# Context chunks of a key/value projection handled by quarters: own release, own load, and high parts alternately by VectorE and ScalarE

## The chip, the cores and the metric

The kernel runs on one core of a Trainium2 chip. The metric is the device time of one execution in microseconds, taken as the median of several runs; lower is better. The names used below: PE is TensorE, DVE is VectorE, ACT is ScalarE, POOL is GpSimd, and SP is SyncE, which only issues DMAs. PEld is the weight load of TensorE.

## What is computed

The reference is a small perceiver layer on `x` (4 x 128 x 512): a cross attention of 16 heads over a context of 2048 tokens, then a causal self attention, then three feed-forward blocks with low-rank corrections. Only the cross attention matters here:

```python
qh = split_heads(layernorm(x) @ Wq.T + bq)       # 4 x 128 queries
kh = split_heads(ctx @ Wk.T + bk)                # ctx: 4 x 2048 x 512
vh = split_heads(ctx @ Wv.T + bv)
attn = softmax(where(mask == 0, -inf, qh @ kh.T * SCALE))
x = x + (attn @ vh) @ Wo.T + bo
```

All inputs and outputs are float32. The kernel keeps that accuracy by splitting each operand of a product into a rounded high part (type fp32r) and a low part, the difference to the original, and multiplying three times: high by high, high by low, low by high.

## The kernel before, in words

**Items and steps.** The cross attention is cut into 8 items (`NI`): 4 batch entries by two halves of the heads, 8 heads each. An item has 32 steps (`NG`): 8 heads by 4 groups of 512 context tokens. All engines run the same loop over a step number n, from -35 to 255 (the last ones with a few more), and each has its own instruction list, written out in the order of that loop. The engines are held together by semaphores alone. Below, "step 11" means n mod 32 = 11 of an item.

**What PE does in a step.** In even steps the scores of half a head (`score`); then `transposes(n)`, four 128 x 128 transposes of the softmax weights; then two pieces of the key/value projection (`kv_part`); then `weighted(n - 2)`, the product of weights and values. `transposes(n)` needs the PSUM bank of step n - 2, so it waits for `ptlo` of step n - 2 (semaphore `pt_lo`). ACT makes the high part `pthi` of a transposed group (`weights_hi`, L925), DVE the low part `ptlo` (`weights_lo`, L1153).

**The projection runs one item ahead.** It has 16 tiles per item (`TILES`), each of 4 pieces, so a tile takes two steps; tile m runs in steps 2m - 35 and 2m - 34 (`tile_step(m)` is the second). Each tile works on one of 4 chunks of 512 context tokens. After a tile, ACT takes its high part (`large_part`, L871 and L905) and DVE its low part (`rest_part`, L1122 and L1128), both in odd steps, one step after the tile.

**Chunks.** There are 32 chunks, g = 0 to 31, and two buffers, g mod 2. A chunk is 4 quarters k of 128 x 512: `craw` as loaded, `chi` its high part, `clo` its low part. Chunk g takes the buffer of chunk g - 2, once PE has read that for the last time. The stations of a chunk are

1. SP: `ctx_load(g)` at `chunk_step(g)`, one step after the last tile that reads chunk g - 2: one wait on `kv_mm`, then four DMAs of 256 KB (L322).
2. At `chunk_step(g) + 2`: `ctx_hi(g)`, four casts in a row, of even chunks by DVE (L1052), of odd chunks by ACT (L889). In the DVE's list the four stand after `rest_part` and ahead of `weights_lo(n)`; in the ACT's list they come last in the step.
3. POOL in the same step: `ctx_lo(g)`, four subtractions (L494), each after its cast.
4. PE: each first use of a quarter waits for its `clo`.

In numbers of steps within an item, the chunks are cast in these steps and first needed by PE in these: cast in 11 and needed in 13 (by a value tile, all four quarters within that one step); cast in 15, needed in 21; cast in 23, needed in 29; cast in 31, needed in 3 of the next item. Those of 11 and 23 are even chunks (DVE), those of 15 and 31 odd ones (ACT). The chunks cast in 11, 15 and 23 take buffers whose last reader is a key tile, the one of 31 a buffer whose last reader is a value tile, which reads quarters out of step with its pieces.

**Other work in the lists.** SP also issues the stacking of the keys (L363, three DMAs each), and for 24 chunks of feed-forward weights a store (L394, L395) and three loads (L387 to L389), which wait for POOL (`ffn_lo`, `lora_added`). POOL does the arithmetic of these weights (L508 to L523), after `ctx_lo` in a step that has both.

## Time and profile before

| | |
|---|---|
| median of 3 runs | 990.75 us |
| the three runs | 991.81, 990.75, 979.78 us |
| the profiled execution | 982.66 us |
| its span | 980.9 us |
| TensorE: matmul busy, share of the span | 858.5 us, 88% |
| VectorE | 680.3 us, 69% |
| ScalarE | 529.2 us, 54% |
| GpSimd | 434.1 us, 44% |
| mean granted TensorE clock | 0.963 |

The views used below all come from the one profiled execution. Times in them are microseconds from the start of its span. A line such as `L1052` is a line of the kernel before. "Idle before, releaser" says how long an engine sat idle before an instruction, and which instruction's signal ended that. The steps 0 to 255 of the cross attention lie between about 109 and 743 us.

### The profile page before, as it was taken

What the parts mean: (1) busy time and instruction counts of PE and PEld (TensorE: products, weight loads), DVE (VectorE), ACT (ScalarE), POOL (GpSimd) and SP (SyncE); (2) the same over time, 40 slices, a digit from 0 to 9 for tenths busy, and PEclk for the clock granted to TensorE, in tenths of its full rate; (3) what the DMA queues carried; (4) which work ended last, traced back from release to release, by engine and by line L of the source; (5) the groups of instructions that cost most, each with busy time, mean ns of one, the idle gap of its engine ahead of it and who ended that gap; (6) DMA issues with size and microseconds to landing.
All of it is one profiled execution on the core that took longest, in us unless ns stands there. A gap on an engine that the chain in (4) does not pass through costs nothing.

```text
span 980.9 us, 18130 instructions
## 1 busy us (share of the span) xinstructions
PE 858.5 (88%) x6736; PEld 732.4 (75%) x6736; DVE 680.3 (69%) x1419; ACT 529.2 (54%) x889; POOL 434.1 (44%) x397
## 2 busy tenths in 40 slices
PE   2889788999999989889999998999878698578897
PEld 1778777887788778778888877888766487456785
DVE  7554565766767656687767676677896539877666
ACT  2464646566575556557566665766773247522222
POOL 5544555568565634565666574332332122400020
PEclk9989999999999989999999999999999799888999
DMA  9768866967778555668768649553822042022201
GB/s 279 202 226 240 230 176 186 236 194 207 202 209 234 163 143 138 171 202 212 222 189 236 175 153 256 152 143 76 223 66 87 1 172 87 1 83 90 86 1 43
DMA packets 81996, 156.70 MB, mean 160 GB/s; under 512 B 13043, under 2 KB 21235, under 8 KB 81779
## 3 DMA queue, kind: packets, MB, share of 16 engines
q1 hardware_dynamic: 81908, 155.55, 55.5%
q8 instruction: 54, 0.88, 0.4%
q14 instruction: 34, 0.27, 0.1%
HBM read 83.15 MB, written 22.02 MB: 107 GB/s over the span
## 4 chain that ended last, share of the span: by engine, by line
PE 57%; DVE 18%; POOL 7%; DMA 6%; SPq 5%; issue 4%; ACT 3%; ACTq 0%; DVEq 0%; POOLq 0%
PE ps L700 8%; POOL clo L494 5%; PE ps L673 5%; PE ps L674 5%; PE ps L675 4%; PE ps L688 4%; PE ps L663 4%; PE ps L665 4%; PE ps L664 4%; DMA craw<-in_ctxT 3%; PE ps L718 3%; SPq L363 2%; DVE ptlo L1153 2%; PE ps L719 2%; PE ps L758 2%
## 5 line engine op out<-in xcount | busy, mean ns | idle before, releaser
L925 ACT CAST pthi<-ps 128x512 f16<-128x512 f32 x256 | 149.7, 586 | 225.6 <-PE ps L700 225.5
L494 POOL TENSOR_TENSOR clo<-craw,chi 128x512 fp32r<-128x512 f32 x128 | 169.0, 1350 | 121.9 <-DVE chi L1052 68.5
L700 PE MATMUL ps<-ident,sm 128*128 128x128 f32 x1024 | 160.7, 280 | 40.7 <-DVE ptlo L1153 40.2
L1153 DVE TENSOR_TENSOR ptlo<-ps,pthi 128x512 f16<-128x512 f32 x256 | 173.6, 682 | 27.4 <-ACT pthi L925 27.0
L700 PEld LDWEIGHTS ps<-ident,sm 128*128 128x128 f32 x1024 | 118.0, 142 | 64.4 <-DVE ptlo L1153 30.0
L673 PE MATMUL ps<-whi,chi 128*128 128x256 f32 x512 | 156.7, 306 | 8.3 <-DVE rest L1128 4.2
L919 ACT ACTIVATE sm<-sm,nb 128x1024 f32<-128x1024 f32 x128 | 147.9, 1155 | 0.2
L674 PE MATMUL ps<-whi,clo 128*128 128x256 f32 x512 | 146.3, 286 | 0.0
L675 PE MATMUL ps<-wlo,chi 128*128 128x256 f32 x512 | 146.1, 285 | 0.0
L663 PE MATMUL ps<-chi,whi 128*128 128x512 f32 x256 | 111.0, 434 | 5.2 <-issue 3.6
L673 PEld LDWEIGHTS ps<-whi,chi 128*128 128x128 f32 x512 | 99.4, 194 | 11.5 <-POOL clo L494 5.0
L1122 DVE SCALAR_TENSOR_TENSOR kparts<-ps,b_k,kparts 128x512 fp32r<-128x512 f32 x64 | 48.0, 750 | 78.9 <-ACT kparts L871 78.9
L665 PE MATMUL ps<-clo,whi 128*128 128x512 f32 x256 | 102.1, 399 | 0.0
L664 PE MATMUL ps<-chi,wlo 128*128 128x512 f32 x256 | 101.1, 395 | 0.0
L674 PEld LDWEIGHTS ps<-whi,clo 128*128 128x128 f32 x512 | 99.5, 194 | 0.6
L675 PEld LDWEIGHTS ps<-wlo,chi 128*128 128x128 f32 x512 | 99.2, 194 | 0.0
L688 PE MATMUL ps<-kst,qst 96*128 96x512 f32 x256 | 92.5, 443 | 0.5 <-DVE mx L1142 0.4
L1142 DVE CUSTOM_DVE_ANT_0 sm<-ps,mbias 128x1024 f32<-128x1024 f32 x64 | 77.9, 1217 | 8.2 <-PE ps L688 7.4
L1142 DVE CUSTOM_DVE_ANT_0 sm<-ps,mbias,mx 128x1024 f32<-128x1024 f32 x64 | 81.7, 1277 | 2.0 <-PE ps L688 1.3
L502 POOL TENSOR_TENSOR vh_odd<-rest,vh_odd 128x512 bf16<-128x512 f32 x32 | 36.3, 1139 | 71.6 <-ACT vh_odd L912 71.6
L758 PE MATMUL ps<-Whi,aThi 128*128 128x512 f32 x128 | 54.3, 425 | 11.0 <-DVE aTlo L1221 8.0
L502 POOL TENSOR_TENSOR vh_even<-rest,vh_even 128x512 bf16<-128x512 f32 x32 | 36.3, 1137 | 58.8 <-ACT vh_even L912 58.8
(168 smaller groups left out, 1854.3 us busy)
## 6 DMA issues: line engine op xcount, KB each, us to landing
kst<-kparts SPq DMA_DIRECT2D x384, 128.0 KB, 3.5
craw<-in_ctxT SPq DMA_DIRECT2D x128, 256.0 KB, 4.9
lora_scratch<-x_sb SPq DMA_DIRECT2D x24, 256.0 KB, 3.6
x_sb<-in_fqT SPq DMA_DIRECT2D x24, 256.0 KB, 3.0
x_sb<-in_fsT SPq DMA_DIRECT2D x24, 256.0 KB, 3.5
x_sb<-lora_scratch SPq DMA_DIRECT2D x24, 256.0 KB, 4.5
w_scratch<-f_hi SPq DMA_DIRECT2D x24, 256.0 KB, 2.1
w_scratch<-x_sb SPq DMA_DIRECT2D x24, 256.0 KB, 2.6
```

Of the source, the lines that this page charges most:

```text
L494: nc.gpsimd.tensor_tensor(clo[:, g % 2, k], craw[:, g % 2, k], chi[:, g % 2, k].bitcast(F32), ALU.subtract).then_inc(s_c_lo, 1)
L663: nc.tensor.matmul(bank, whi[:, 0, k, ksl(t)], chi[:, buf, k], start=(k == 0), stop=False)
L664: nc.tensor.matmul(bank, wlo[:, 0, k, ksl(t)], chi[:, buf, k], start=False, stop=False)
L665: mm = nc.tensor.matmul(bank, whi[:, 0, k, ksl(t)], clo[:, buf, k], start=False, stop=(k == KD - 1))
L673: nc.tensor.matmul(out_ap, chi[:, buf, kk, ksl(q)], whi[:, 1, kk], start=(kk == 0), stop=False)
L674: nc.tensor.matmul(out_ap, clo[:, buf, kk, ksl(q)], whi[:, 1, kk], start=False, stop=False)
L675: mm = nc.tensor.matmul(out_ap, chi[:, buf, kk, ksl(q)], wlo[:, 1, kk], start=False, stop=(kk == KD - 1))
L700: mm = nc.tensor.transpose(ps[:, 4 + n % TB, ksl(y)], sm[:, h % 2, ksl(4 * t + y)], ident[:])
L919: nc.scalar.activation(s, s, ACT.Exp, bias=nb[:, h % 2, 0:1], scale=SCALE).then_inc(exps, 1)
L925: nc.scalar.copy(pthi[:, n % PTR], ps[:, 4 + n % TB].rearrange("p (y q) -> p y q", y=4)).then_inc(pt_hi, 1)
L1142: nc.vector.tensor_tensor_reduce(sm[:, h % 2, s], ps[:, 0:2].rearrange("p c t -> p (c t)"), mbias[:, s], 1.0, mx[:, h % 2, 0:1] if half el ...
L1153: nc.vector.tensor_tensor(ptlo[:, n % PTR], ps[:, 4 + n % TB].rearrange("p (y q) -> p y q", y=4), pthi[:, n % PTR], ALU.subtract).then_inc ...
```

## The change

A chunk is no longer handled whole but by quarters.

- **Release.** Where the last reader of the old chunk is a key tile, PE signals after each of its first three pieces (`s_cr`, one semaphore for each chunk of an item), since piece k of a key tile reads quarter k alone. Quarter k of the new chunk is loaded after signal k, the last one after `kv_mm` as before. Where the last reader is a value tile, all four quarters still wait for `kv_mm`.
- **Load.** `ctx_load(g, k)` issues one quarter. For key tiles, quarters 0 and 1 stand one step earlier in SP's list (`quarter_step`), at the head of that step; quarters 2 and 3 stand where all four stood.
- **High parts.** For every chunk from g = 2 on, DVE casts quarters 0 and 2, ACT quarters 1 and 3; quarters 0 and 1 in `chunk_step(g) + 2` as before, quarters 2 and 3 one step later. In the DVE's list the cast now stands behind `weights_lo(n)`, not ahead of it.
- **Counts.** POOL waits for the count of the engine that cast the quarter (`high_count`). Its own place and its four subtractions are unchanged.

```diff
--- before.py
+++ after.py
@@ -87,6 +87,15 @@
     if g < 2:
         return None
     return tile_step(NTILE * ((g - 2) // NKC) + LAST_USE[(g - 2) % NKC]) + 1
+
+
+def high_count(g, k):
+    return k + 1 if g < 2 else KD + 2 * (g - 2) + k // 2 + 1
+
+
+def quarter_step(g, k):
+    early = k < 2 and TILES[LAST_USE[(g - 2) % NKC]][0] == "k"
+    return chunk_step(g) - (1 if early else 0)
 
 
 def v_rank(m):
@@ -244,7 +253,8 @@
         q_out = sem("q_stored")
         s_w_hi, s_w_lo = sem("kv_weights_hi"), sem("kv_weights_lo")
         s_c = [[sem("ctx_loaded%d_%d" % (n, k)) for k in range(KD)] for n in range(2)]
-        s_c_hi, s_c_lo = [sem("ctx_hi_even"), sem("ctx_hi_odd")], sem("ctx_lo")
+        s_c_hv, s_c_ha, s_c_lo = sem("ctx_hi_by_vector"), sem("ctx_hi_by_scalar"), sem("ctx_lo")
+        s_cr = [sem("ctx_quarter_read%d" % c) for c in range(NKC)]
         kv_mm = sem("kv_mm_done")
         kv_hi = sem("kv_hi_ready")
         kv_lo = sem("kv_lo_ready")
@@ -312,17 +322,20 @@
                 for a, w in enumerate((wkT, wvT)):
                     sp.dma_start(into[:, a], wview(w)[:, :, 256 * p:256 * p + 256]).then_inc(s_w[a], 16)
 
-            def ctx_load(g):
+            def ctx_load(g, k):
 
                 i, c = g // NKC, g % NKC
                 if g >= 2:
-                    last = NTILE * ((g - 2) // NKC) + LAST_USE[(g - 2) % NKC]
-                    sp.wait_ge(kv_mm, last + 1)
-                for k in range(KD):
-                    sp.dma_start(craw[:, g % 2, k], ctxT_v[:, k, (i % 4) * S2 + 512 * c:(i % 4) * S2 + 512 * c + 512]
-                                 ).then_inc(s_c[g % 2][k], 16)
-
-            ctx_load(0)
+                    old, last = (g - 2) // NKC, LAST_USE[(g - 2) % NKC]
+                    if TILES[last][0] == "k" and k < KD - 1:
+                        sp.wait_ge(s_cr[(g - 2) % NKC], (KD - 1) * old + k + 1)
+                    else:
+                        sp.wait_ge(kv_mm, NTILE * old + last + 1)
+                sp.dma_start(craw[:, g % 2, k], ctxT_v[:, k, (i % 4) * S2 + 512 * c:(i % 4) * S2 + 512 * c + 512]
+                             ).then_inc(s_c[g % 2][k], 16)
+
+            for k in range(KD):
+                ctx_load(0, k)
             load_kv_weights(0, wraw)
             sp.dma_start(b_k[:, :, 0:2], bk.rearrange("p (a m) -> p a m", a=2)).then_inc(s_cst, 16)
             sp.dma_start(b_v[:], bv).then_inc(s_cst, 16)
...
@@ -397,8 +411,9 @@
             stack_queries(0)
             for n in range(-NG - AHEAD, NT):
                 for g in range(2, NKC * NI):
-                    if chunk_step(g) == n:
-                        ctx_load(g)
+                    for k in range(KD):
+                        if quarter_step(g, k) == n:
+                            ctx_load(g, k)
                 for i in range(max(0, n // NG), min(NI, n // NG + 2)):
                     for h in range(HI):
                         for half in range(2):
@@ -490,7 +505,8 @@
             def ctx_lo(g):
 
                 for k in range(KD):
-                    pool.wait_ge(s_c_hi[g % 2], KD * (g // 2) + k + 1)
+                    by_vector = g == 0 or (g >= 2 and k % 2 == 0)
+                    pool.wait_ge(s_c_hv if by_vector else s_c_ha, high_count(g, k))
                     nc.gpsimd.tensor_tensor(clo[:, g % 2, k], craw[:, g % 2, k], chi[:, g % 2, k].bitcast(F32),
                                             ALU.subtract).then_inc(s_c_lo, 1)
 
@@ -675,6 +691,8 @@
                         mm = nc.tensor.matmul(out_ap, chi[:, buf, kk, ksl(q)], wlo[:, 1, kk], start=False, stop=(kk == KD - 1))
                 if k == KD - 1:
                     mm.then_inc(kv_mm, 1)
+                elif kind == "k" and m % NTILE == LAST_USE[c]:
+                    mm.then_inc(s_cr[c], 1)
 
             def score(p):
                 i, h, half = p // (2 * HI), p // 2 % HI, p % 2
@@ -882,11 +900,9 @@
                 act.wait_ge(s_q, m + 1)
                 ident_bias(qparts[:, 0, m], ps[:, 4 + m], b_q[:, m:m + 1]).then_inc(s_qh, 1)
 
-            def ctx_hi(g):
-
-                for k in range(KD):
-                    act.wait_ge(s_c[g % 2][k], 16 * (g // 2 + 1))
-                    nc.scalar.copy(chi[:, g % 2, k], craw[:, g % 2, k]).then_inc(s_c_hi[g % 2], 1)
+            def ctx_hi(g, k):
+                act.wait_ge(s_c[g % 2][k], 16 * (g // 2 + 1))
+                nc.scalar.copy(chi[:, g % 2, k], craw[:, g % 2, k]).then_inc(s_c_ha, 1)
 
             def large_part(m):
 
...
@@ -949,9 +966,10 @@
                         mid_part(m)
                 if (n + 3) % 2 == 0 and 0 <= (n + 3) // 2 < NPAIR:
                     exp_half((n + 3) // 2)
-                for g in range(3, NKC * NI, 2):
-                    if chunk_step(g) + 2 == n:
-                        ctx_hi(g)
+                for g in range(2, NKC * NI):
+                    for k in (1, 3):
+                        if chunk_step(g) + 2 + k // 2 == n:
+                            ctx_hi(g, k)
                 if 0 <= n - (LSTEP[0] - 4) < 2 * NF:
                     lora_high(n - (LSTEP[0] - 4))
                 if n - 1 in LSTEP:
@@ -1045,11 +1063,9 @@
                 wait(dve, kv_mm, 4 * NTILE * p)
                 nc.vector.tensor_copy(whi[:, a], source[:, a]).then_inc(s_w_hi, 1)
 
-            def ctx_hi(g):
-
-                for k in range(KD):
-                    dve.wait_ge(s_c[g % 2][k], 16 * (g // 2 + 1))
-                    nc.vector.tensor_copy(chi[:, g % 2, k], craw[:, g % 2, k]).then_inc(s_c_hi[g % 2], 1)
+            def ctx_hi(g, k):
+                dve.wait_ge(s_c[g % 2][k], 16 * (g // 2 + 1))
+                nc.vector.tensor_copy(chi[:, g % 2, k], craw[:, g % 2, k]).then_inc(s_c_hv, 1)
 
 
             def rstd(mark, need, tiles):
...
@@ -1185,13 +1202,14 @@
                 for m in range(NTILE * NI):
                     if tile_step(m) + 1 == n:
                         rest_part(m)
-                for g in range(2, NKC * NI, 2):
-                    if chunk_step(g) + 2 == n:
-                        ctx_hi(g)
                 if n in (NG * (NI - 1) + 8, NG * (NI - 1) + 16, NG * (NI - 1) + 24):
                     weight_hi(n % NG // 8 - 1)
                 if 0 <= n < NT:
                     weights_lo(n)
+                for g in range(2, NKC * NI):
+                    for k in (0, 2):
+                        if chunk_step(g) + 2 + k // 2 == n:
+                            ctx_hi(g, k)
                 if 0 <= n - (LSTEP[0] - 4) < 2 * NF:
                     lora_stack(n - (LSTEP[0] - 4))
                 if n >= 16 and (n - LAG) % 16 == 0:
```

VectorE's list in step 11 of item 1. `ISA` is the masked maximum of the scores (L1142), `kparts` and `rest` are `rest_part`. Before:

```order
L1142 ISA mx 128x1
L1153 TENSOR_TENSOR ptlo<-ps,pthi 128x512 [waits weights_hi_ready]
L1128 TENSOR_TENSOR rest<-ps,vh_even 128x512 [waits v_low_ready,kv_hi_ready]
L1052 CAST chi<-craw 128x512 [waits ctx_loaded0_0]
L1052 CAST chi<-craw 128x512 [waits ctx_loaded0_1]
L1052 CAST chi<-craw 128x512 [waits ctx_loaded0_2]
L1052 CAST chi<-craw 128x512 [waits ctx_loaded0_3]
L1153 TENSOR_TENSOR ptlo<-ps,pthi 128x512 [waits weights_hi_ready]
L1142 ISA sm,mx<-ps,mbias,mx 128x1024 [waits scores_done,scores_masked,weights_transposed]
```

And of the change, at the same place, where line numbers are shifted (L1170 is `weights_lo`, L1145 and L1139 `rest_part`, L1159 the masked maximum, L1068 the cast):

```order
L1159 ISA mx 128x1
L1170 TENSOR_TENSOR ptlo<-ps,pthi 128x512 [waits weights_hi_ready]
L1145 TENSOR_TENSOR rest<-ps,vh_even 128x512 [waits v_low_ready,kv_hi_ready]
L1170 TENSOR_TENSOR ptlo<-ps,pthi 128x512 [waits weights_hi_ready]
L1068 CAST chi<-craw 128x512 [waits ctx_loaded0_0]
L1159 ISA sm,mx<-ps,mbias,mx 128x1024 [waits scores_done,scores_masked,weights_transposed]
L1159 ISA mx 128x1
L1165 TENSOR_SCALAR nb<-mx 128x1 [waits scores_masked]
L1170 TENSOR_TENSOR ptlo<-ps,pthi 128x512 [waits weights_hi_ready]
L1068 CAST chi<-craw 128x512 [waits ctx_loaded0_2]
L1139 SCALAR_TENSOR_TENSOR kparts<-ps,b_k,kparts 128x512 [waits kv_hi_ready]
```

The `ptlo` of step 11 has moved from behind four casts to ahead of one, and the second cast stands behind the `ptlo` of step 12.

SP's list around step 12 of item 0, whose chunk is cast in step 15. Before:

```order
L363 DMA kst<-kparts 32x1024 x2
L394 DMA w_scratch<-f_hi 128x512 [waits ffn_lo]
L395 DMA w_scratch<-x_sb 128x512
L387 DMA x_sb<-in_fqT 128x512 [waits lora_added,ffn_chunk_stored0]
L388 DMA x_sb<-in_fsT 128x512
L389 DMA x_sb<-lora_scratch 128x512
L322 DMA craw<-in_ctxT 128x512 [waits kv_mm_done]
L322 DMA craw<-in_ctxT 128x512 x3
L363 DMA kst<-kparts 32x1024 [waits scores_done,kv_lo_ready]
```

Of the change (L334 is the load of a quarter, L408 and L409 the store of weights, L401 to L403 their loads, L377 the stacking of keys):

```order
L377 DMA kst<-kparts 32x1024 x2
L334 DMA craw<-in_ctxT 128x512 [waits ctx_quarter_read1] x2
L408 DMA w_scratch<-f_hi 128x512 [waits ffn_lo]
L409 DMA w_scratch<-x_sb 128x512
L401 DMA x_sb<-in_fqT 128x512 [waits lora_added,ffn_chunk_stored0]
L402 DMA x_sb<-in_fsT 128x512
L403 DMA x_sb<-lora_scratch 128x512
L334 DMA craw<-in_ctxT 128x512 [waits ctx_quarter_read1]
L334 DMA craw<-in_ctxT 128x512 [waits kv_mm_done]
```

Two of the four quarters now stand ahead of the five weight DMAs and of their wait for POOL, two still behind them.

## Rows read from the trace of the kernel before

**Rows 1.** The page's chain that ended last, shares of the span by engine.

```profile
PE 57%; DVE 18%; POOL 7%; DMA 6%; SPq 5%; issue 4%; ACT 3%; ACTq 0%; DVEq 0%; POOLq 0%
```

**Rows 2.** Busy time by stretch: start:end, length, engines busy (instructions), granted clock, DMA share, GB/s.

```profile
109.00:700.00 591.00, 554.28 (x4895) 478.59 (x4895) 417.79 (x711) 364.93 (x560) 330.98 (x288) 0.99 0.67 186
...
156.00:161.00 5.00, 4.16 (x23) 3.28 (x23) 4.19 (x8) 3.50 (x6) 4.92 (x6) 0.66 0.25 54
...
599.00:606.00 7.00, 6.04 (x41) 5.65 (x42) 5.64 (x11) 2.80 (x4) 4.49 (x5) 0.76 0.87 200
```

**Rows 3.** Waits, 109 to 700 us: who waited for whom, us, times, longest.

```profile
PE ps L700 <- DVE ptlo L1153: 32.4, 19, 2.7
...
DVE kparts L1122 <- ACT kparts L871: 64.8, 41, 4.6
DVE rest L1128 <- ACT vh_odd L905: 38.8, 29, 1.8
```

**Rows 4.** Timeline of PE: first and last such gap of step 13, then of step 25.

```profile
141.07 0.33 PE L700 MATMUL ps<-ident,sm 128*128 128x128 f32 x1 [1.62 <-DVE ptlo L1153]
652.33 0.44 PE L700 MATMUL ps<-ident,sm 128*128 128x128 f32 x2 [1.62 <-DVE ptlo L1153]
177.04 0.33 PE L700 MATMUL ps<-ident,sm 128*128 128x128 f32 x1 [1.77 <-DVE ptlo L1153]
599.96 0.33 PE L700 MATMUL ps<-ident,sm 128*128 128x128 f32 x1 [2.46 <-DVE ptlo L1153]
```

**Rows 5.** Timeline of steps 12 to 17 in item 0, then of item 3: SP, ACT, PE.

```profile
144.07 0.34 SPq L394 DMA_DIRECT2D w_scratch<-f_hi  x1
147.35 1.85 SPq L322 DMA_DIRECT2D craw<-in_ctxT  x4
151.66 1.28 ACT L889 CAST chi<-craw 128x512 fp32r<-128x512 f32 x2 [2.53 <-DMA craw<-in_ctxT]
...
156.84 0.74 PE L700 MATMUL ps<-ident,sm 128*128 128x128 f32 x4 [2.69 <-DVE ptlo L1153]
...
415.12 0.41 PE L700 MATMUL ps<-ident,sm 128*128 128x128 f32 x2 [2.31 <-DVE ptlo L1153]
```

**Rows 6.** Timeline of PE at the start of item 0.

```profile
111.38 0.30 PE L700 MATMUL ps<-ident,sm 128*128 128x128 f32 x1 [1.46 <-DVE ptlo L1153]
```

**Rows 7.** Timeline of steps 11 to 13 in item 2: DVE, then ACT, POOL, PE.

```profile
305.83 0.69 DVE L1128 TENSOR_TENSOR rest<-ps,vh_odd 128x512 f32<-128x512 f32 x1 [1.75 <-ACT vh_odd L905]
306.44 3.59 DVE L1052 CAST chi<-craw 128x512 fp32r<-128x512 f32 x4
309.95 0.68 DVE L1153 TENSOR_TENSOR ptlo<-ps,pthi 128x512 f16<-128x512 f32 x1
310.56 1.27 DVE L1142 CUSTOM_DVE_ANT_0 sm<-ps,mbias,mx 128x1024 f32<-128x1024 f32 x1
...
305.68 1.16 ACT L919 ACTIVATE sm<-sm,nb 128x1024 f32<-128x1024 f32 x1
307.40 0.58 ACT L925 CAST pthi<-ps 128x512 f16<-128x512 f32 x1 [0.56 <-PE ps L700]
...
306.93 5.48 POOL L494 TENSOR_TENSOR clo<-craw,chi 128x512 fp32r<-128x512 f32 x4 [2.33 <-DVE chi L1052]
...
310.69 0.66 PE L700 MATMUL ps<-ident,sm 128*128 128x128 f32 x4 [1.62 <-DVE ptlo L1153]
...
312.13 0.28 PE L675 MATMUL ps<-wlo,chi 128*128 128x256 f32 x1
312.47 0.38 PE L673 MATMUL ps<-whi,chi 128*128 128x256 f32 x1
```

**Rows 8.** Instructions on the chunk buffers: duration ns min/median/max, first and last start.

```profile
L494 POOL TENSOR_TENSOR clo<-craw,chi x128: 1260/1293/2265, 22.2 to 664.7; 128x512 fp32r<-128x512 f32 x128
L1052 DVE CAST chi<-craw x64: 411/427/1522, 18.0 to 650.2; 128x512 fp32r<-128x512 f32 x64
L889 ACT CAST chi<-craw x64: 611/622/630, 36.7 to 661.8; 128x512 fp32r<-128x512 f32 x64
```

9 lines of the change are left out of this document (6 added, 3 removed).

## The prediction

> **What bounds the kernel now.** I first read the chain that ended last. PE holds 57% of it, DVE 18%, POOL 7%, DMA 6% [rows 1]. The windows narrow this down: from 109 to 700 us, where projection and attention run together, PE is busy 554.3 of 591 us at a granted clock of 0.99 [rows 2]. So only about 37 us are open there. The waits say what nearly all of it is: 32.4 us in 19 gaps before the transposes L700, all ended by the DVE's `ptlo` [rows 3].
>
> The timeline sorts the 19 gaps by step. Seven stand before the transposes of step 13, one in each item 0 to 6, the first and the last of 1.62 us. Six stand before those of step 25, items 0 to 5, from 1.77 to 2.46 us, 12.3 us in all [rows 4]. Both kinds follow the steps (11 and 23) in which DVE casts a whole chunk. The six add up to 1.77 + 1.77 + 2.10 + 1.77 + 2.46 + 2.46. Two more, 2.69 and 2.31 us, stand before step 17 of items 0 and 3 [rows 5]. One of 1.46 us is at the very start [rows 6]. The last three are small and belong to no chunk.
>
> How a cast group makes the gap is seen in item 2. DVE is done with `rest_part` at 306.5, casts for 3.59 us, and only then makes the `ptlo` of step 11, done at 310.63. PE could not begin step 13 before 310.69 and had been idle for 1.62 us by then [rows 7]. A cast takes 0.43 us at the median and 1.52 at the longest; alone, four would take 1.7 us [rows 8]. The surplus appears once POOL subtracts: the third and fourth cast each sit until a POOL operation ends.
>
> **What the change does at step 23 (even chunks with time to spare).** `ptlo` now comes right behind `rest_part`, so the gap before step 25 has no cause left. `clo` of this chunk is needed only in step 29, four steps after its last cast, so nothing else takes the gap's place. Gain: 12.3 us. The last of these gaps was also followed by a fall of the granted clock to 0.76 over 7 us [rows 2], which is 1.7 us of full speed lost. PE had been idle for 2.46 us just before. Bounds 0 and 1.7; I take 1.7, since a stretch with no such idle time is granted 0.99 on the mean [rows 2].
>
> **What it does at step 11 (even chunks needed two steps later).** Here the gap of 1.62 us also loses its cause, but a second chain ends almost with it. In item 2 POOL's four subtractions run from 306.93 to 312.41. PE is at the fourth quarter of step 13 at 312.25 (the matmul of 312.13 and 0.12 more, the distance of these matmuls) and starts it at 312.47 [rows 7]. PE was thus already 0.2 us late on POOL, so DVE's stall is mostly hidden behind POOL's chain. In the new order, from the same end of `rest_part` at 306.5: `ptlo` to 307.1, first cast to 307.5, so POOL starts 0.6 later than it did. ACT is free of its exponential at 306.84 and casts quarter 1 by 307.5, in time. POOL ends quarters 0 and 1 at about 308.8 and 310.1 (1.26 each). DVE goes on with the masked maximum and its two small followers (1.5 us) and the `ptlo` of step 12 (0.6), so its cast of quarter 2 begins at 309.6, inside POOL's second operation, sits it out and ends at 310.5. POOL's other two end at 311.8 and 313.1. PE therefore passes the fourth quarter at 313.1 and not at 312.47: a loss of 0.7 us a chunk, 4.9 us for seven. PE's wait does not vanish here; it moves from `ptlo` to `clo`. Below, the price is bounded by 0 (POOL is not started later, because ptlo was not ready to be made) and above by 2.0 (the cast of quarter 2 waits for one POOL operation more).
>
> The Trainium skill's page "SBUF — State Buffer", section "SBUF: two separate sides", says that GpSimd and a two-port VectorE copy exclude each other for a whole instruction, whichever began first. The trace agrees: 1.52 against 0.43 us for the same cast, a difference just under one subtraction [rows 8]. The rule speaks against this part of the change, since a cast placed in the middle of POOL's chain must meet it; by it the sum would still be the above, which has the meeting in it.
>
> **The early loads.** At step 15 of item 0, SP was held by POOL (the store L394 at 144.07), issued its four context loads only from 147.35, and ACT stood for them 2.53 us before the first cast at 151.66 alone. `pthi` came late, then `ptlo`, and PE idled 2.69 us. Item 3 repeats it with 2.31 us [rows 5]. Quarters 0 and 1 now stand ahead of that store. Quarters 2 and 3 are issued at about the old 147.35, but as the first two of their kind and not the third and fourth, about 0.9 us earlier, and they are wanted one step (over 2 us) later. I take the 5.0 us of gaps as gained, plus the clock: over 5 us after the first gap it was granted at 0.66, 1.7 us lost [rows 2]; after the second I count no such loss. Against it I hold 0.5 us for a fourth quarter that is still late, because it is cast ahead of nothing but the next `pthi`. Sum 6.2 us, bounds 2 and 6.7. The gap of 1.46 us at the start [rows 6] follows the casts of step -1, whose four loads are not early ones; only their last two are wanted later. I take 0.5 of it, bounds 0 and 1.5. The other early loads (steps 11 and 23) were waited for by nobody that held PE.
>
> **Costs of the added casts.** DVE gets 60 casts for the chunks from g = 2, as before 60 (15 chunks by 4) and ACT keeps 60; no cast is added, they are spread. On DVE each pair of steps now has two, 0.85 us if free, 3.0 if both are blocked by POOL. The cover is DVE's own waiting: before `rest_part` it stands for ACT 64.8 us in 41 cases and 38.8 in 29, 1.5 us each [rows 3], and 1.75 us in the case shown [rows 7]. Typically one of the two is blocked (quarter 2, by the subtraction of quarter 1), which makes 1.9 us. `ptlo` in turn is wanted by PE only two steps on. So I price this at 0. If only the mean cover of 1.5 counts, 0.4 us is left over for each of the 26 chunks cast from step 11 of item 0 on, 10 us: the upper bound. ACT's casts fall from 2.5 us in a row (0.62 each) to 0.62 twice, at steps 15 and 31 a relief, at 11 and 23 an addition; ACT is busy 364.9 of 591 us [rows 2] and stands before the next `pthi` for 0.56 us in item 2, which the 0.62 just uses up [rows 7]. Price 0, bound 0.1 us each. The four early waits of SP hold back what is queued behind them, key stacking and weight DMAs, by less than a step; nobody waits for these at the moment. The tail after 743 us is untouched.
>
> **The sum.** 12.3 + 1.7 + 6.2 + 0.5 - 4.9 = 15.8 us less. The profiled execution took 982.66, so it would take 966.9. Two of the three timed runs were at 991, one at 979.78, and the profiled one is near the low one. I scale to the median: 990.75 less 1.6% is 974.8, and since a run can fall near either level I say 974.
>
> **Rivals.**
> 1. *The low parts take it all.* If POOL's chain at step 11 ends 2.5 to 3 us later per chunk and not 0.7, because quarter 2 comes behind a whole step of DVE's work, seven chunks cost 17 to 21 us and the result is 987 to 991. For it: PE needs all four quarters in one step, and already waits 0.2. Against it: I find DVE's list at that point free of waits.
> 2. *More than I count.* The step 11 chunks lose nothing, and PE, no longer pausing, keeps its clock everywhere. Then 12.3 + 1.7 + 6.7 + 1.5 = 22.2 us, 968; with the low level of runs 958.
> 3. *DVE blocked by POOL (the other side).* If both casts of most chunks wait for POOL, DVE has 3.0 us more in two steps against 1.5 of cover: 1.5 us for 26 chunks, 39 us, less the 15.8 gained, 23 us slower, 1014. It begins to decide where the mean loss passes 0.6 us a chunk. By the skill's rule above this needs POOL busy at every cast; POOL is busy 331 of 591 us [rows 2], and the cast of quarter 0 comes before POOL's chain of that chunk, so one meeting per chunk is the likelier.
> 4. *The loads are as late as before.* The early issue waits in SP's list behind other work, and only step 23 pays: 12.3 + 1.7 - 4.9 = 9.1 us, 982. It is inside the next paragraph's "same".
>
> **Chances.** My sum, with its bounds (11 to 20 us): 0.47. Rival 1: 0.15. Rival 2: 0.18. Rival 3: 0.08. Rival 4: 0.12. A measurement of this kernel can tell about 2% from no change, 971 and below or 1011 and above. Faster by that: rival 2 and a third of my own case, 0.33. Slower: most of rival 3, 0.06. Same: 0.61. My sum's own range is 960 to 980. The range for 8 in 10 takes in rivals 2 and 4 and part of 1: 958 to 989.
>
> **What would show it.** Right: no gap before the transposes of steps 13 and 25 ended by `ptlo`; POOL's `clo` as the releaser of PE in step 13, seven or more waits, 1 to 3 us each over its matmuls; four casts of a chunk no longer adjacent on DVE; no wait of ACT over 1 us for `craw` at step 15. Each item some 2.5 to 3 us shorter. Wrong: gaps before L700 in steps 17 or 19 (blocked casts), or `clo` waits that sum to more than 3 us an item.

## The result, and the profile after

The changed kernel took 974.67 us at the median of 20 runs (968.39 to 984.19), the kernel before 990.92 us (20 runs, 979.78 to 999.45). The ratio of the two, from undisturbed runs alone, is 0.9887 with an interval of 0.9862 to 0.9912; the medians above give 0.984, and what makes up the difference I cannot show. The change is thus faster by 1.1 to 1.6%, which is inside the "same" of the forecast, and the 974.67 lie beside the forecast's 974. By the ratio the gain is 11 us, by the medians 16 us; the forecast had 16.

The profiled execution of the change was the longest of its 20 (984.19 us), so I profiled the same kernel again, under the name change_again. That execution took 975.81 us (span 974.1); the four runs have a median of 972.99 us, at a ratio of 0.9790 (0.9744 to 0.9837) to the kernel before on that chip. The rows below are of change_again, unless they say otherwise.

The waits of PE from 100 to 691 us, the stretch that answers to [rows 3]. Columns: who waited for whom, us, times, longest.

```profile
PE ps L689 <- POOL clo L510: 12.1, 20, 1.0
PE ps L718 <- DVE ptlo L1170: 8.6, 7, 3.3
PE ps L679 <- issue: 3.6, 1, 3.6
```

Before, 32.4 us in 19 gaps were ended by `ptlo` [rows 3]. Now 8.6 us in 7 are, and POOL's `clo`, which was in no row of PE's waits, ends 12.1 us in 20. The sum fell from 32.4 to 20.7 us. The page of the first profiled execution says the same of the chain that ended last, against [rows 1]:

```profile
PE 62%; DVE 18%; DMA 6%; POOL 4%; issue 4%; ACT 3%; SPq 2%; DVEq 0%; ACTq 0%; POOLq 0%
```

PE holds 62% instead of 57%. The windows of change_again, to be set beside [rows 2] (start:end, length, busy us of PE, PEld, DVE, ACT, POOL with their instructions, granted clock, DMA share, GB/s):

```profile
309.00:313.00 4.00, 4.00 (x25) 3.71 (x21) 1.93 (x3) 0.59 (x1) 2.19 (x3) 0.57 0.43 103
...
479.00:483.00 4.00, 3.16 (x27) 2.78 (x28) 2.27 (x3) 1.75 (x3) 3.92 (x5) 1.00 0.95 279
100.00:691.00 591.00, 566.59 (x4919) 489.94 (x4918) 411.36 (x714) 365.61 (x560) 328.39 (x289) 0.97 0.68 188
```

Over the whole stretch PE is busy 566.6 of 591 us, against 554.3, but at a granted clock of 0.97 instead of 0.99. The first row lies just behind step 13 of item 2: PE has work without a pause there, and is granted 0.57. The row of 479 us takes in the last pauses of step 13 of item 4 and what follows them; the clock did not fall there. This is the part of the result that the forecast did not have.

**Step by step.** A finer account: the distance between the first transposes of neighbouring steps, less that distance where the step holds neither a gap nor a fall of the clock. I call it the excess. Summed over items 0 to 6, in us, worked out from the timeline of PE (the last column is the time at the half clock up to 695 us, of the records of the granted clock, without falls that began before step 0):

```
kernel         steps 12-14  steps 17-19  steps 24-28  half clock
before             15.2         6.9         14.7         13.7
before_again       17.1         8.5         18.7         30.7
after              28.3         0            5.2         27.3
change_again       27.3         1.1          2.4         30.7
```

(before_again is one more look at the kernel before, experiment 5.) The change gave up all of the gap ahead of step 25 and of the late loads at step 17, and paid 10 to 13 us at steps 12 to 14. Steps are counted here by the groups of four transposes: by this count the gaps that the prediction has before step 17 stand before step 18 ([rows 5], at 156.84 us), for the `pthi` held up by the last cast of step 15 is that of step 16, and `ptlo` of step 16 is what the transposes of step 18 wait for. The table's steps are those in which the time is lost, from one group of transposes to the next.

The ramp ahead of the first transposes differs too, but with no sign: they began at 105.1 and 107.5 us before, at 106.8 and 101.1 after, and between 100.1 and 107.5 in all the kernels run here. From the transposes of step 255 to the end it is 239 to 240 us in all four, but 233 to 240 in the kernels of the experiments.

One pause is the same in every profile of this document, before and after. In step 29 of item 2 PE sits idle for 3.60 us and the profile shows nothing that it waits for; of change_again:

```profile
353.38 0.69 PE L679 MATMUL ps<-chi,whi 128*128 128x512 f32 x1 [3.60 <-issue]
353.00:357.00 4.00, 3.62 (x15) 2.74 (x16) 0.00 (x0) 0.00 (x0) 2.60 (x2) 0.57 0.52 156
```

The clock fell during this pause or within 1 us behind it in all twelve profiles, for 3.4 or 6.8 us. That is 6.8 of the 13.7 us at the half clock of the forecast's profile, and no order of the casts touches it. Its cause stays open.

**Step 13 now.** The chain that the forecast worked out for item 2, in change_again. DVE from `rest_part` on:

```profile
301.14 0.69 DVE L1145 TENSOR_TENSOR rest<-ps,vh_odd 128x512 f32<-128x512 f32 x1 [0.15 <-ACT vh_odd L921]
301.75 0.68 DVE L1170 TENSOR_TENSOR ptlo<-ps,pthi 128x512 f16<-128x512 f32 x1
302.35 0.42 DVE L1068 CAST chi<-craw 128x512 fp32r<-128x512 f32 x1
302.68 1.28 DVE L1159 CUSTOM_DVE_ANT_0 sm<-ps,mbias,mx 128x1024 f32<-128x1024 f32 x1
...
304.07 0.68 DVE L1170 TENSOR_TENSOR ptlo<-ps,pthi 128x512 f16<-128x512 f32 x1
304.67 0.99 DVE L1068 CAST chi<-craw 128x512 fp32r<-128x512 f32 x1
```

POOL's four subtractions in the same steps:

```profile
302.84 2.54 POOL L510 TENSOR_TENSOR clo<-craw,chi 128x512 fp32r<-128x512 f32 x2 [2.38 <-DVE chi L1068]
305.74 2.51 POOL L510 TENSOR_TENSOR clo<-craw,chi 128x512 fp32r<-128x512 f32 x2 [0.36 <-DVE chi L1068]
```

And PE in step 13, where each L689 begins a quarter:

```profile
305.43 0.39 PE L689 MATMUL ps<-whi,chi 128*128 128x256 f32 x1 [0.23 <-POOL clo L510]
...
307.07 0.39 PE L689 MATMUL ps<-whi,chi 128*128 128x256 f32 x1 [1.02 <-POOL clo L510]
...
308.30 0.39 PE L689 MATMUL ps<-whi,chi 128*128 128x256 f32 x1 [0.61 <-POOL clo L510]
```

`ptlo` stands right behind `rest_part` and ahead of the first cast. The cast of quarter 2 (304.67) meets POOL's second subtraction and takes 0.99 us instead of 0.42; POOL then stands 0.36 us for it. PE starts quarters 1, 2 and 3 each as soon as POOL has delivered, with three pauses of 1.86 us in all. Before, there was one pause of 1.62 us ahead of the transposes [rows 4] and 0.2 us ahead of the last quarter [rows 7].

### The profile page after: what moved, and what is told of

Same layout as the page of the kernel before. It is cut to its first block, busy times and chain, and to the rows that moved or that the text cites. A ratio compares the mean times of both kernels' runs of the same rounds, so it can differ in the third digit from the quotient of the medians.

```text
span 982.5 us, 18130 instructions
## 1 busy us (share of the span) xinstructions
PE 868.6 (88%) x6736; PEld 740.6 (75%) x6736; DVE 672.7 (68%) x1419; ACT 529.8 (54%) x889; POOL 429.1 (44%) x397
## 4 chain that ended last, share of the span: by engine, by line
PE 62%; DVE 18%; DMA 6%; POOL 4%; issue 4%; ACT 3%; SPq 2%; DVEq 0%; ACTq 0%; POOLq 0%
PE ps L718 9%; PE ps L706 5%; PE ps L689 5%; PE ps L690 5%; PE ps L691 5%; PE ps L679 4%; PE ps L681 4%; PE ps L680 4%; PE ps L736 4%; DMA craw<-in_ctxT 3%; POOL clo L510 3%; DVE ptlo L1170 3%; DVE sm L1159 3%; PE ps L737 2%; PE ps L776 2%
## 5 line engine op out<-in xcount | busy, mean ns | idle before, releaser
L510 POOL TENSOR_TENSOR clo<-craw,chi 128x512 fp32r<-128x512 f32 x128 | 164.1, 1304 | 145.7 <-DVE chi L1068 135.6
L718 PE MATMUL ps<-ident,sm 128*128 128x128 f32 x1024 | 163.1, 283 | 18.2 <-DVE ptlo L1170 17.7
L689 PE MATMUL ps<-whi,chi 128*128 128x256 f32 x512 | 160.6, 314 | 20.6 <-POOL clo L510 15.2
L1170 DVE TENSOR_TENSOR ptlo<-ps,pthi 128x512 f16<-128x512 f32 x256 | 173.7, 683 | 6.0 <-ACT pthi L941 5.1
L718 PEld LDWEIGHTS ps<-ident,sm 128*128 128x128 f32 x1024 | 120.4, 144 | 41.0 <-DVE ptlo L1170 12.1
L689 PEld LDWEIGHTS ps<-whi,chi 128*128 128x128 f32 x512 | 101.6, 198 | 26.9 <-POOL clo L510 19.9
L1139 DVE SCALAR_TENSOR_TENSOR kparts<-ps,b_k,kparts 128x512 fp32r<-128x512 f32 x64 | 48.0, 750 | 89.0 <-ACT kparts L889 88.8
L690 PEld LDWEIGHTS ps<-whi,clo 128*128 128x128 f32 x512 | 101.6, 198 | 0.6
L1159 DVE CUSTOM_DVE_ANT_0 sm<-ps,mbias 128x1024 f32<-128x1024 f32 x64 | 78.0, 1219 | 26.8 <-PE ps L706 26.8
L1159 DVE CUSTOM_DVE_ANT_0 sm<-ps,mbias,mx 128x1024 f32<-128x1024 f32 x64 | 81.8, 1279 | 2.7 <-PE ps L706 2.3
L776 PE MATMUL ps<-Whi,aThi 128*128 128x512 f32 x128 | 54.3, 424 | 11.0 <-DVE aTlo L1239 8.0
L905 ACT CAST chi<-craw 128x512 fp32r<-128x512 f32 x64 | 39.6, 620 | 36.2 <-DMA craw<-in_ctxT 36.1
```

The costliest lines, as they stand in the source:

```text
L510: nc.gpsimd.tensor_tensor(clo[:, g % 2, k], craw[:, g % 2, k], chi[:, g % 2, k].bitcast(F32), ALU.subtract).then_inc(s_c_lo, 1)
L689: nc.tensor.matmul(out_ap, chi[:, buf, kk, ksl(q)], whi[:, 1, kk], start=(kk == 0), stop=False)
L690: nc.tensor.matmul(out_ap, clo[:, buf, kk, ksl(q)], whi[:, 1, kk], start=False, stop=False)
L718: mm = nc.tensor.transpose(ps[:, 4 + n % TB, ksl(y)], sm[:, h % 2, ksl(4 * t + y)], ident[:])
L1159: nc.vector.tensor_tensor_reduce(sm[:, h % 2, s], ps[:, 0:2].rearrange("p c t -> p (c t)"), mbias[:, s], 1.0, mx[:, h % 2, 0:1] if half el ...
L1170: nc.vector.tensor_tensor(ptlo[:, n % PTR], ps[:, 4 + n % TB].rearrange("p (y q) -> p y q", y=4), pthi[:, n % PTR], ALU.subtract).then_inc ...
```

## The experiments

My theory after these readings: (a) the four DVE casts ahead of `ptlo` were the gap of step 25, and moving them frees it; (b) at step 13 POOL's chain of four subtractions sets the end, and costs about 0.5 us an item more than DVE's stall did; (c) the fall of the clock behind the pauses of step 13 costs more than the pauses' growth. Rivals: that the early loads, not the order on DVE, made the gain; that two casts per step, not POOL, are what PE waits for; that the clock's falls are chance and owe nothing to the change.

### 1. The change once more (change_again)

No edit. Its rows stand above.

> The change itself, profiled once more. If the half-speed stretches of TensorE's clock right behind step 13 (six of seven items in the first profile of the change, none in the profile before) come from the pauses there, they are seen again in most items, and the pauses themselves (about 0.24, 1.02 and 0.61 us, for clo) in all seven. If they were chance, they fall elsewhere or are missing while the pauses stay. The late loads of that profile (step 24 of item 2, step 31 of item 5) should move or vanish if they are chance of the DMA queues. Time 970 to 980 us.

Measured: 972.99 us (969.54 to 975.81), ratio 0.9790 (0.9744 to 0.9837). The gaps of step 13 repeat to 0.02 us in items 1 to 6 (0.23, 1.02, 0.61). Two things do not repeat between the two profiles of this one kernel: in which items the clock falls, and by how much a load is late (a gap of 2.46 us before step 27 of item 2 in the first, 1.40 in the second). A single profile is therefore good for the pauses at step 13, and poor for these two.

### 2. Only the new place of the casts (move_only)

The kernel before, with DVE's four casts of even chunks behind `weights_lo(n)`; chunks whole, loads as before.

```diff
-                for g in range(2, NKC * NI, 2):
-                    if chunk_step(g) + 2 == n:
-                        ctx_hi(g)
...
+                for g in range(2, NKC * NI, 2):
+                    if chunk_step(g) + 2 == n:
+                        ctx_hi(g)
```

> The kernel before with one edit: DVE's four casts of an even chunk stand behind ptlo of their step, not ahead. My theory: the gap before step 25 (12.3 us over six items) goes, but the four casts (3.6 us) now hold the masked maximum and ptlo of the next step, so a gap of about 1.4 us appears before step 26; at step 13 POOL starts 0.6 us later and the pauses for clo appear as in the change. Net near zero: 983 to 993 us. Rival: the place of the casts alone is the gain, and the time falls by 12 us or more, to 979 or less.

Measured: 987.33 us, ratio 0.9911 (0.9875 to 0.9948). The gap does not vanish, it moves one instruction down DVE's list. The timeline of PE ahead of the scores of step 26 of items 0, 2 and 5:

```profile
180.33 0.73 PE L688 MATMUL ps<-kst,qst 96*128 96x512 f32 x2 [1.48 <-DVE mx L1142]
...
347.87 0.73 PE L688 MATMUL ps<-kst,qst 96*128 96x512 f32 x2 [0.95 <-DVE mx L1142]
...
605.44 0.73 PE L688 MATMUL ps<-kst,qst 96*128 96x512 f32 x2 [1.28 <-DVE mx L1142]
```

The four casts now delay the masked maximum, which has to be done before PE may write the next scores. Six such gaps cost 6.2 us, where six ahead of the transposes cost 12.3 [rows 4]. At step 13 PE waits for `clo` with 0.51, 0.79 and 0.62 us in item 2, an excess of 2.76 us an item against 2.17 before. The clock fell behind step 13 in 4 of 7 items, and steps 12 to 14 hold 28 us of excess, as much as in the change. At steps 17 to 19 there are 1.4 us, against 6.9 and 8.5 before, although the loads are those of before. So the place alone brings about 1%, and half of the gain at step 25 needs the split into two steps.

### 3. The change without the early loads (whole_loads)

```diff
-    early = k < 2 and TILES[LAST_USE[(g - 2) % NKC]][0] == "k"
-    return chunk_step(g) - (1 if early else 0)
+    return chunk_step(g)
...
-                    if TILES[last][0] == "k" and k < KD - 1:
-                        sp.wait_ge(s_cr[(g - 2) % NKC], (KD - 1) * old + k + 1)
-                    else:
-                        sp.wait_ge(kv_mm, NTILE * old + last + 1)
+                    sp.wait_ge(kv_mm, NTILE * old + last + 1)
```

> The change without its early loads: all four quarters wait for kv_mm and stand in SP's list at chunk_step, as before. My theory: the gaps before step 17 of items 0 and 3 come back, 2 to 3 us each with a fall of the clock in one of them, so 4 to 7 us above the change; the gap before step 25 stays away. Rival, that the early loads are the change's whole gain: back to the time of before, 988 or more.

Measured: 979.2 us, ratio 0.9849 (0.9801 to 0.9897), 6.2 us above change_again on the same chip, with intervals that just overlap. The profile says where, in item 0:

```profile
135.79 1.12 PE L712 MATMUL ps<-ident,sm 128*128 128x128 f32 x4 [4.78 <-DVE ptlo L1164]
...
161.29 0.66 PE L712 MATMUL ps<-ident,sm 128*128 128x128 f32 x4 [1.98 <-DVE ptlo L1164]
```

The second, before step 19, is the late load of step 15, come back one step later (1.98 us where it was 2.69 [rows 5]); in change_again there is 0.90 us. That of item 3 (2.31 us) did not come back. What ACT waits for in item 0, here and then in change_again:

```profile
154.75 0.62 ACT L899 CAST chi<-craw 128x512 fp32r<-128x512 f32 x1 [2.59 <-DMA craw<-in_ctxT]
158.32 0.62 ACT L899 CAST chi<-craw 128x512 fp32r<-128x512 f32 x1 [1.94 <-DMA craw<-in_ctxT]
...
154.22 0.62 ACT L905 CAST chi<-craw 128x512 fp32r<-128x512 f32 x1 [3.36 <-DMA craw<-in_ctxT]
```

The early issue takes away the wait for quarter 1; quarter 3 is late in both. The time agrees with the forecast's 6.2 us, the place does not. At steps 17 to 19 whole_loads has 2.4 us of excess (change_again 1.1), and at steps 24 to 28 it has 0.1 (2.4). It loses more at steps 10 to 14 and 0 to 3, by 3.5 and 2.5 us: the gap of 4.78 us before step 11 has a counterpart of 3.29 in change_again, where ACT waits for the stacking of keys as it did before (6.5 and 5.0 us, against 2.9 before), and the time at the half clock is 38.5 us and not 30.7. I cannot tell these from chance.

### 4. Chunk of step 11 one step sooner (step_earlier)

The change, but the chunk that PE needs in step 13 is cast and subtracted in steps 10 and 11 instead of 11 and 12. All other chunks stay.

```diff
+def cast_step(g):
+    return chunk_step(g) + (1 if g % NKC == 2 else 2)
...
-                    if chunk_step(g) + 2 == n:
+                    if cast_step(g) == n:
...
-                        if chunk_step(g) + 2 + k // 2 == n:
+                        if cast_step(g) + k // 2 == n:
```

> The change, with the casts and the low parts of the chunk of step 11 one step earlier (10 and 11 instead of 11 and 12), which its early loads allow. My theory: clo is ready about 2.6 us sooner, the pauses in step 13 vanish (2.3 us for each of seven items), and with them the half-speed stretches behind them (about 1.7 us for each of six): 16 us for the pauses alone, 26 with the clock, so 948 to 960 us. Rival, the clock falls whatever step 13 does: 16 us at most and half-speed stretches remain in steps 13 to 15. Rival, the quarters land too late for step 10: ACT and DVE wait for craw there, and a new gap before step 12 or 13 takes back the gain.

Measured: 955.28 us, ratio 0.9623 (0.9577 to 0.9669), 17.7 us less than change_again on the same chip. The waits of PE from 100 to 668 us:

```profile
PE ps L722 <- DVE ptlo L1174: 9.7, 8, 2.8
PE ps L683 <- issue: 3.6, 1, 3.6
PE ps L693 <- POOL clo L514: 2.8, 4, 1.0
```

The waits for `clo` fell from 12.1 us in 20 to 2.8 in 4. The excess of steps 12 to 14 is 5.0 us for the seven items (27.3 in change_again), and no fall of the clock stands behind step 13 in any of them. Of the 22.3 us, about 9 are the clock's (worked out below). The forecast's own step, "POOL's chain ends last at step 13", is shown by this: the chain begun one step sooner, and nothing else, takes most of the cost away. The steps 17 to 19 have 1.5 us here, so with the early loads the gap of step 18 stays small also when PE is early.

### 5. The kernel before once more (before_again)

No edit. It is to tell whether the profile on which the forecast was built is typical.

> The kernel before, profiled once more, since its first profile (982.7 us) lies below the median of its runs (991). If the runs at 991 differ from it by the clock, the half-speed stretches between 109 and 700 us are more than the three of the first profile, with the same gaps before steps 13 and 25. If they differ by late loads, new gaps ended by ptlo stand in steps 17, 2 or 26.

Measured: 994.19 us, against 982.66 of the execution in [rows 1 to 8]. The gaps of step 13 (1.62 or 1.64 us, one of 2.06) and of step 25 (1.78 to 2.00, one of 3.77) stand at the same places. What differs most is the clock behind them; the ramp is 2.4 us longer too, and the gap before step 2 is 2.71 us and not 1.46. At step 25 of item 0 the timeline of PE has

```profile
181.70 0.66 PE L700 MATMUL ps<-ident,sm 128*128 128x128 f32 x4 [1.98 <-DVE ptlo L1153]
```

and the windows behind this gap, and behind the one of 3.77 us in item 5, have

```profile
182.00:186.00 4.00, 4.00 (x26) 3.73 (x25) 2.93 (x6) 2.21 (x3) 3.86 (x5) 0.57 0.93 211
...
612.00:616.00 4.00, 3.67 (x21) 3.58 (x22) 3.57 (x7) 2.21 (x3) 3.87 (x4) 0.57 0.95 226
```

while in the profile of the forecast the same gap of 1.77 us [rows 4] was followed by

```profile
177.00:186.00 9.00, 8.96 (x87) 8.56 (x88) 7.19 (x12) 5.53 (x9) 4.93 (x5) 1.00 0.75 201
```

So the kernel before also loses to the clock behind its gaps: 30.7 us at the half clock in this execution, against 13.7 in the profile of the forecast, which was a low one. Two profiles cannot tell how common either is.

### 6. Four quarters in one step, shared by DVE and ACT (one_step)

The change, with both casts of each engine in `chunk_step(g) + 2`. This gives POOL its inputs sooner at step 13, and puts two casts in a row on DVE.

```diff
-                        if chunk_step(g) + 2 + k // 2 == n:
+                        if chunk_step(g) + 2 == n:
```

> The change, but all four quarters cast in one step (two by DVE behind ptlo, two by ACT). My theory of the chain at step 13: its end is set by POOL's start and four subtractions of 1.26 us, and the second step adds at most the 0.36 us that POOL stands before quarter 2; so the pauses for clo stay within 0.4 us of the change's 1.9 us an item, and the time is that of the change, 970 to 978, with a gap back at step 17 or 18 where loads are late. Rival: quarters 2 and 3 coming a step later are what makes the pauses; then they shrink by 1 us or more an item, with the clock falls, and the time is 962 or less.

Measured: 976.91 us, ratio 0.9841 (0.9759 to 0.9923); on that chip the kernel before is at 987.84, so it stands level with the change, not above. The waits of PE, 105 to 700 us:

```profile
PE ps L689 <- POOL clo L510: 11.2, 21, 0.6
PE ps L706 <- DVE mx L1159: 7.9, 7, 3.2
PE ps L718 <- DVE ptlo L1170: 4.8, 8, 0.9
```

At step 13 the pauses are 1.6 us an item, as expected, and the excess is 2.4 to 2.5 us where the clock holds (2.7 in the change); the clock fell in 3 of 7 items. Against it come 7.9 us ahead of the scores, of the kind of move_only but mostly in other places: 3.22 and 1.44 us ahead of those of step 2 of items 0 and 1, and 1.80 ahead of step 26 of item 2. Gaps of 0.7 us are back before step 18 of items 0 and 3. The two kinds of loss trade against each other, so the split over two steps buys nothing at step 13; its gain lies at the other chunks.

### 7 and 8. Casts ahead of the low parts at step 13 alone (first_ahead, first_only)

first_ahead: for the chunk of step 11 alone, DVE's casts of quarters 0 and 2 both stand ahead of `weights_lo`; its edit moves quarter 2 as well as quarter 0. first_only: quarter 0 alone.

```diff
+                for g in range(2, NKC * NI):
+                    for k in (0, 2):
+                        if chunk_step(g) + 2 + k // 2 == n and g % NKC == 2:
+                            ctx_hi(g, k)
...
-                        if chunk_step(g) + 2 + k // 2 == n:
+                        if chunk_step(g) + 2 + k // 2 == n and g % NKC != 2:
```

> The change, but in step 11 quarter 0 is cast ahead of ptlo, so POOL starts 0.6 us sooner, while quarter 2 stays behind the ptlo of step 12. If POOL's start sets the end of its chain, the pause before the last quarter shrinks by 0.6 us an item, 4 us in all plus some clock: 965 to 970. If the cast of quarter 2 sets it, POOL stands 0.6 us longer before quarter 2 and the end moves by 0.2 at most: 971 to 976. I expect the second.

```diff
+                for g in range(6, NKC * NI, NKC):
+                    if chunk_step(g) + 2 == n:
+                        ctx_hi(g, 0)
...
-                        if chunk_step(g) + 2 + k // 2 == n:
+                        if chunk_step(g) + 2 + k // 2 == n and not (k == 0 and g in range(6, NKC * NI, NKC)):
```

> The run first_ahead moved the casts of quarter 0 and of quarter 2 ahead of ptlo (of steps 11 and 12), where its expectation spoke of quarter 0 alone; its chain ended 0.6 us sooner. Here quarter 0 alone is moved. If POOL's start sets the end of the chain, the last subtraction again ends 0.6 us sooner than in the change and the time is that of first_ahead, 966 to 971. If the cast of quarter 2 sets it, POOL starts 0.6 us sooner and stands about 0.9 us before quarter 2 where it stood 0.36, the pauses keep the change's 1.9 us an item, and the time stays at 971 to 976. I expect the second.

Measured: first_ahead 968.47 us, ratio 0.9777 (0.9706 to 0.9849); first_only 972.99 us, ratio 0.9815 (0.9778 to 0.9851). In both the pauses at `clo` are two and no longer three, 0.91 + 0.60 and 0.93 + 0.61 us, and the excess of an item is 2.1 us where the clock holds. So moving quarter 0 alone takes 0.6 us off the chain, all that the two together do: it undoes the price that the change has at step 13. I had expected the opposite of both, that the cast of quarter 2 sets the end; it is POOL's start that does. The time of first_only lies in the range that I named for my own case, but by the clock and not for its reason. The clock decides the rest. It fell behind step 13 in 1 of 7 items of first_ahead and in 6 of 7 of first_only, with pauses that are alike to 0.02 us. The difference of 4.5 us between the two is thus no property of the edits that I can show.

### 9. The cost doubled (step_later)

The chunk of step 11 cast one step later (steps 12 and 13), the opposite of step_earlier.

```diff
+def cast_step(g):
+    return chunk_step(g) + (2, 2, 3, 2)[g % NKC]
...
```

> The suspected cost doubled: the change with the casts and low parts of the chunk of step 11 one step later (12 and 13). My theory: the pauses for clo in step 13 grow from 1.9 us an item by one step less DVE's wait, 2 to 2.5 us, so 14 to 18 us over seven items, and the clock falls behind step 13 in all seven items, 2 to 4 us each: 987 to 997 us. Rival, that the half-speed stretches have another cause: they do not become more or longer, and the time is 985 to 989.

Measured: 1002.11 us (996.68 to 1006.24), ratio 1.0109 (1.0064 to 1.0154), above what I expected. PE in step 13 of item 2:

```profile
316.38 0.36 PE L693 MATMUL ps<-whi,chi 128*128 128x256 f32 x1 [1.95 <-POOL clo L514]
317.53 0.39 PE L693 MATMUL ps<-whi,chi 128*128 128x256 f32 x1 [0.56 <-POOL clo L514]
319.15 0.58 PE L693 MATMUL ps<-whi,chi 128*128 128x256 f32 x1 [1.01 <-POOL clo L514]
320.38 0.58 PE L693 MATMUL ps<-whi,chi 128*128 128x256 f32 x1 [0.22 <-POOL clo L514]
```

Four pauses, 3.74 us, where the change has 1.86. The excess is 7.1 to 9.5 us an item, 54.3 in all, and the clock fell in all seven. The last two rows show it: the same matmul takes 0.58 us and not 0.39, since the clock had already fallen between the pauses. It had also fallen for longer (64.9 us at the half clock in the stretch, 30.7 in change_again).

### 10. The best of both (best)

As step_earlier, with quarter 2 of that chunk ahead of `weights_lo`, and the chunks of steps 15 and 23 one step later, since nobody needs them then.

```diff
+def cast_step(g):
+    return chunk_step(g) + (3, 2, 1, 3)[g % NKC]
...
```

> step_earlier with two more edits: quarter 2 of that chunk is cast ahead of ptlo of step 11, which should end its last pause in step 13 (0.6 to 1 us in four of seven items), and the chunks cast in steps 15 and 23 are cast one step later (16 and 24), since they are needed only in 21 and 29, so that a late load no longer holds ACT and DVE. Expected: no wait for clo over 0.3 us in step 13, no gap in steps 17, 18 and 26; step_earlier had 4.9 us of excess in step 13 and 5.4 in the others: 945 to 953 us. If late loads hold something else, the gaps of 26 stay and it is 950 to 955.

Measured: 953.27 us (949.52 to 954.67), ratio 0.9641 (0.9579 to 0.9702), just above what I had expected. Waits for `clo` of 0.47 to 0.73 us remain in step 13 of items 0, 2 and 4, 2.0 us in all, where I had expected none over 0.3. The later casts remove the gaps before steps 18, 19 and 27. Before the scores of step 28 come new ones, 1.92 us in item 2 and 0.41 in item 0, ended by the stacking of keys (`kst`). It is 2.0 us below step_earlier by the medians, in another set of runs; by their ratios to the kernel before the two are alike (0.9641 and 0.9623, intervals overlapping). The gain beyond both kernels is that of step_earlier, and the rest brings nothing that I could measure.

## Why the prediction came out, point by point

**The gap before step 25 (12.3 us, with 1.7 of clock).** Right. No such gap is left in either profile of the change; the excess of steps 24 and 25 went from 14.7 us to 0. Both halves are needed: the casts alone behind `ptlo` (move_only) leave 6.2 us ahead of the scores.

**The early loads (6.2 us).** The gap went, the credit is not shown. The excess at steps 17 to 19 fell from 6.9 and 8.5 us to 0 and 1.1. But it is only 2.4 in whole_loads, without the early issue, and 1.4 in move_only, whose loads are wholly those of before. In item 3 of move_only PE had lost some 2 us more at steps 12 to 14 than before, and the gap before step 18 was 1.21 us and not 2.31: a later PE finds the same load less late. So the early issue itself is seen to save 1.3 us there, and lateness did not leave the kernel. Over the whole trace ACT's casts of the first profile waited longer for `craw` than before, 36.1 us against 15.6. The longest, in step 24 of item 2:

```profile
347.29 0.62 ACT L905 CAST chi<-craw 128x512 fp32r<-128x512 f32 x1 [5.37 <-DMA craw<-in_ctxT]
```

Its load, of a pair that SP began to issue at 336.67 us, was there only after 10 us. It gave a gap of 2.46 us before step 27. A gap stands there, of 1.40 to 3.78 us, in all six profiles that have the early loads and cast this chunk's quarters in steps 23 and 24, and in none of before, move_only and whole_loads. In all, steps 24 to 28 lost 5.2 us in the first profile and 2.4 in the second, against 0.1 in whole_loads. The forecast held 0.5 us for this (the "fourth quarter that is still late"), which was too little.

**The start (0.5 us).** Not shown. The gap before the first steps moves between 0.6 and 2.7 us from one profile to the next, of either kernel.

**The chain at step 13 (4.9 us of loss, 0.7 a chunk).** The mechanism was right, nearly to the tenth: in item 2 the second cast stood in POOL's second subtraction, POOL and not `ptlo` ended PE's waits, and there were 20 of them with 12.1 us. The forecast had 2.5 us from the start of DVE's first cast to that of its second (307.1 to 309.6); the trace has 302.35 and 304.67, 2.3 us. The pauses of 1.86 us an item lie in the 1 to 3 us that the forecast named. The loss as such is 2.70 us of excess less 2.17, thus 0.5 us an item and not 0.7, 3.7 us for seven.

**What the sum did not have: the clock behind step 13.** This is the step that failed. The forecast priced the fall of the clock behind the gaps that vanish (1.7 us twice) and put at nothing, without a reason, the one behind the pauses that take their place. Excess of steps 12 to 14, in us, item by item, worked out from the timeline; a * marks an item in which the granted clock fell to half (1.2 GHz) in these steps or just behind:

```
item            0      1      2      3      4      5      6
before         2.2    2.2    2.2    2.2    2.2    2.2    2.2
before_again   2.2    2.2    2.2    2.2    4.0*   2.2    2.2
after          4.3*   4.2*   4.3*   4.3*   4.3*   2.7    4.3*
change_again   1.9    4.2*   4.3*   4.3*   2.7    4.3*   5.6*
first_only     1.9    3.7*   3.7*   3.7*   3.7*   3.7*   3.7*
step_earlier   1.1    1.5    1.1    0.1    1.2    0.1    0.1
```

An item without a fall costs 2.7 us in the change (1.9 in item 0 of change_again, which has two pauses of 0.26 and 0.62 us behind a fall at step 10), one with a fall of 3.4 us costs 4.3, so such a fall costs 1.6 us (half of 3.4 is 1.7). It came in 11 of 14 items of the change and in 1 of 14 before. So the loss at step 13 was 12 to 13 us and not 4.9: 3.7 for the chain, the other 8 to 9 for the clock.

**Why the time was still right.** By luck: errors of either sign made up for each other. The forecast took the profile of before as typical but for a scale, and counted only 1.7 + 1.7 us of clock as gained. In before_again, an execution at 994.19 us, steps 17 to 28 hold 27.2 us of excess and not 21.6, mostly because the clock fell behind five of these gaps and not two, and so removing them returned some 6 us more than was counted. The clock lost at step 13 (8 to 9 us) and the loads that are late elsewhere (2 to 5 us) took that back and more. The balance does not close to the microsecond: the three stretches of the first table together fell by 13.5 us from before_again to change_again, whose times lie 18.4 apart, of which 6.4 are the ramp; from before to after they fell by 3.3, while the second execution was 1.5 us the longer. The time at the half clock is 30.7 us in one execution of either kernel.

**The signs.** Those for the mechanism came: no gap ended by `ptlo` before steps 13 and 25, POOL's `clo` as PE's releaser in step 13, no wait of ACT for quarter 1 in step 15 of items 0 and 3. "Each item some 2.5 to 3 us shorter" did not: items 0 to 6 together took 591.7 and 601.6 us before, 591.5 and 588.4 after, so 0 to 2 us an item. One sign of being wrong is there at a small size, the gap of 0.90 us before step 19 of item 0.

**The rivals.** Rival 1 (17 to 21 us lost by POOL's chain) named the right place and nearly the right size, 12 to 13, but by a longer chain, and the chain grew by 0.5 us an item only. Rival 2 fell: PE does not keep its clock, it loses it at another place. Rival 3 fell, as far as DVE is concerned: DVE's casts took 43.1 us in the change's first profile and 51.6 before, and PE waited 0.2 us for the masked maximum from 100 to 700 us. Rival 4 fell by the gap, which is gone, but is not refuted as to who pays: the early issue is seen to save only 1.3 us.

**What stays open.** Why the clock fell behind step 13 in 6 of 7 items of first_only and 1 of 7 of first_ahead, whose pauses are alike, and in none of the seven of the first profile of before, after one pause of 1.62 us. A single profile of each cannot tell a cause from chance. Counted by item: all 7 of step_later, 16 of 21 in the change's own order (after, change_again and whole_loads together, pauses of 1.9 us), 4 of 7 in move_only (1.9), 3 of 7 in one_step (1.6), 7 of 14 in first_ahead and first_only (1.5), 1 of 14 in the order before (one gap of 1.6), and 0 of 14 with the pauses cut to about 1 us an item or less (step_earlier, best). That the pauses bring the falls is borne out by step_earlier and step_later, whose edits move this one chunk alone; what decides in a single item is not shown. Open too are how much of the gain is the early loads', and the pause of 3.60 us in item 2.

## What to carry to other kernels

When a stall in front of one engine is removed, look for the second chain that ends at nearly the same time and work out its end by itself; and where the pause cannot be removed, count the clock behind it too, for the new pause as for the old. Before spreading a piece of work over more steps, ask when its last part is needed: here one step earlier for one chunk in four brought 17.7 us more, where the whole change had brought 21.6 on that chip. And profile the kernel before twice when a term of a per cent hangs on the clock, since two executions with nearly the same gaps differed by 1.2%.
